# V by two 128x128 products, the output projection in 64x64 tiles, and a new order of the tick

## The diff under test

V is now made by two products with 128x128 operands, after the transposes and into a bank of its own that it shares with the width transform; ScalarE spreads it with four copies in place of two. The output projection takes one row of the strip in each tick, in 64x64 tiles, into columns of the banks of q and k, and the residual is added row by row. In TensorE's tick the values move to the end, and are one tick younger; on VectorE the maximum now comes first and the division last; on ScalarE the exponentials come first and the logarithm and inverse last, and the move of k waits for the move of q. The diff is cut to these parts; left out are the ring of V (8 groups in place of 4), the folding and the squares, which move to other ticks, and the swap of halves that goes with the layout of V.

```diff
-        qkv_banks, score_banks = bank("qkv_banks", 2), bank("score_banks", 2)
+        qk_banks, score_banks = bank("qk_banks", 2), bank("score_banks", 2)
         turn_bank = [bank(f"turn_bank{i}") for i in range(2)]
-        value_bank, out_bank = bank("value_bank"), bank("out_bank")
+        value_bank, yv_bank = bank("value_bank"), bank("yv_bank")
...
-            return (-2, c - 5) if c >= 5 else (-3, c + 3)
+            return (-2, c - 3) if c >= 3 else (-3, c + 5)
...
+        def halves(lo, hi):
+
+            return qk_banks[:].rearrange("p (b n) -> p b n", b=2)[:, :, lo:hi]
...
-            def project(s, c):
+            def project_qk(s, c):
                 if not live(s, -1, c):
                     return
 
-                wait_item(pe, xt_sum, s, -1, NG, NG)
-                wait_item(pe, q_ok, s, -1, NC, c)
+                wait_item(pe, k_ok, s, -1, NC, c)
                 tok = xt[:, (s - 1) % XT, CH * c:CH * (c + 1), :]
                 for i in range(2):
                     for odd in range(2):
                         for ab in range(2):
                             rows, to = slice(64 * ab, 64 * ab + 64), 64 * (ab ^ odd)
                             o = 512 * odd + P * i
-                            nc.tensor.matmul(qkv_banks[to:to + 64, o:o + P], w_qk[rows, i, 64 * ab:64 * ab + 64],
-                                             tok[rows, odd::2, :], start=True, stop=True)
-
-                for pair in range(CH):
-                    for ab in range(2):
-                        for h in range(2):
-                            rows, to = slice(64 * ab, 64 * ab + 64), 64 * h
-                            o = 512 * (ab ^ h) + 2 * P + 2 * HD * pair
-                            last = nc.tensor.matmul(qkv_banks[to:to + 64, o:o + 2 * HD], tok[rows, pair, :],
-                                                    w_v[rows, h].rearrange("p g k -> p (g k)"), start=True, stop=True)
-                last.then_inc(qkv_ps, 1)
+                            last = nc.tensor.matmul(qk_banks[to:to + 64, o:o + P], w_qk[rows, i, 64 * ab:64 * ab + 64],
+                                                    tok[rows, odd::2, :], start=True, stop=True)
+                last.then_inc(qk_ps, 1)
+
+            def project_v(s, c):
+                if not live(s, -1, c):
+                    return
+
+                wait_item(pe, xt_sum, s, -1, NG, NG)
+                wait_item(pe, vd_ok, s, -1, NC, c)
+                if c == 1:
+                    wait_item(pe, y_ok, s, -3, 2, 1)
+                if c == 5:
+                    wait_item(pe, y_ok, s, -3, 2, 2)
+                for q in range(2):
+                    tok = xt[:, (s - 1) % XT, CH * c + 2 * q:CH * c + 2 * q + 2].rearrange("p w n -> p (w n)")
+                    last = nc.tensor.matmul(yv_bank[:, (2 + q) * P:(3 + q) * P], tok, w_v[:], start=True, stop=True)
+                last.then_inc(v_ps, 1)
...
             def project_out(s, c):
-                off, g = ended(c)
-                if g >= NG or not live(s, off):
+                off, r = ended(c)
+                if not live(s, off):
                     return
 
                 wait_item(pe, heads_ok, s, off, NC, NC)
-                wait_item(pe, x1_ok, s, off, NG, g)
-                wait_item(pe, y_ok, s, off - 1, 2, 2)
-                for i in range(GRP):
-                    tok = heads[:, (s + off) % 2, GRP * g + i].rearrange("p w j -> p (w j)")
-                    last = nc.tensor.matmul(out_bank[:, i * P:(i + 1) * P], tok, w_out[:], start=True, stop=True)
+                wait_item(pe, x1_ok, s, off, PS, r)
+                if live(s, -1, c - 1):
+                    wait_item(pe, k_ok, s, -1, NC, c)
+                for i in range(2):
+                    tok = heads[:, (s + off) % 2, 2 * r + i].rearrange("p w j -> p (w j)")
+                    for side in range(2):
+                        for half in range(2):
+                            rows, to = slice(64 * half, 64 * half + 64), slice(64 * side, 64 * side + 64)
+                            o = 512 * (half ^ side) + 3 * P + C * i
+                            last = nc.tensor.matmul(qk_banks[to, o:o + C], tok[rows, to], w_out[rows, rows],
+                                                    start=True, stop=True)
                 last.then_inc(out_ps, 1)
 
             def tick(s, c):
...
                 scores(s, c - 2)
-                values(s, c - 4)
-                if c in (2, 4):
-                    width_transform(s, c // 2 - 1)
-                project(s, c)
                 turn(s, c - 3)
+                project_v(s, c)
                 project_out(s, c)
+                project_qk(s, c)
+                values(s, c - 3)
+                if c in (0, 4):
+                    width_transform(s, c // 4)
...
-            def spread(s, t):
+            def spread_v(s, t):
                 if not live(s, -1, t):
                     return
 
-                wait_item(act, qkv_ps, s, -1, NC, t + 1)
+                wait_item(act, v_ps, s, -1, NC, t + 1)
+                wait_item(act, value_ps, s, -1, NC, t - 7)
+                for odd in range(2):
+                    for h in range(2):
+                        src = yv_bank[64 * odd:64 * odd + 64, 2 * P:4 * P].rearrange("p (q h m k) -> p q h m k", q=2, h=2, k=HD)
+                        dst = v_diag[64 * h:64 * h + 64, t % NC].rearrange("p (q o g) a h k -> p q o (g a) h k", q=2, o=2)
+                        last = nc.scalar.activation(dst[:, :, odd, :, h, :], src[:, :, h], ACT.Copy)
+                last.then_inc(vd_ok, 1)
...
+            def move_k(s, t):
+                if not live(s, -1, t):
+                    return
+
+                wait_item(act, q_ok, s, -1, NC, t + 1)
                 wait_item(act, kh_ok, s, -1, NC, t - 1)
-                part = lambda lo, hi: qkv_banks[:].rearrange("p (b n) -> p b n", b=2)[:, :, lo:hi]
-                nc.scalar.activation(k_sb[:, t % 2].rearrange("p o w n -> p o (w n)"), part(P, 2 * P), ACT.Identity,
+                nc.scalar.activation(k_sb[:, t % 2].rearrange("p o w n -> p o (w n)"), halves(P, 2 * P), ACT.Identity,
                                      bias=b_in[:, 1:2]).then_inc(k_ok, 1)
-                wait_item(act, value_ps, s, -1, NC, t - 3)
-                for h in range(2):
-                    rows = slice(64 * h, 64 * h + 64)
-                    src = part(2 * P, 3 * P)[rows].rearrange("p b (m k) -> p b m k", k=HD)
-                    dst = v_diag[rows, t % 4, :, :, h, :].rearrange("p m a k -> p a m k")
-                    last = nc.scalar.activation(dst, src if h == 0 else src[:, ::-1], ACT.Copy)
-                last.then_inc(vd_ok, 1)
+
...
             def tick(s, c):
-                inverse_sums(s, c - 4)
-                if c in (2, 4) and live(s, -3):
-                    half = c // 2 - 1
-
-                    wait_item(act, y_ps, s, -3, 2, half + 1)
-                    slot = (s - 3) % 2
-                    if half == 0 and s >= 5:
-                        act.wait_ge(y_stored[slot], (s - 3) // 2 * 64)
-                    nc.scalar.activation(width_modes[:, slot, half], out_bank[:, 0:2 * C], ACT.Copy).then_inc(y_ok, 1)
-                spread(s, c)
+                if c % 2 == 1:
+                    square(s, c)
                 exponentials(s, c - 3)
-                if 1 <= c < 5 and live(s, -3):
-                    q = c - 1
-
-                    wait_item(act, x1_ok, s, -3, NG, NG)
-                    wait_item(act, sum_ok, s, -3, NG, q - 1)
-                    nc.scalar.activation(sq[:, q % 2, :], xs[:, (s - 3) % RING, 2 * q:2 * q + 2].rearrange("p r i a c -> p (r i a c)"),
-                                         ACT.Square).then_inc(sq_ok, 1)
+                spread_v(s, c)
+                move_k(s, c)
+                inverse_sums(s, c - 3)
+                if c in (0, 4):
+                    move_modes(s, c // 4)
...
-                wait_item(dve, vd_ok, s, -1, NC, t + 1)
+                wait_item(dve, qk_ps, s, -1, NC, t + 1)
                 nc.vector.tensor_scalar(q_sb[:, t % 4].rearrange("p o w n -> p o (w n)"),
-                                        qkv_banks[:].rearrange("p (b n) -> p b n", b=2)[:, :, 0:P], b_q[:], None,
+                                        halves(0, P), b_q[:], None,
                                         ALU.add).then_inc(q_ok, 1)
 
             def residual(s, c):
-                off, g = ended(c)
-                if g >= NG or not live(s, off):
-                    return
-
-                wait_item(dve, out_ps, s, off, NG, g + 1)
+                off, r = ended(c)
+                if not live(s, off):
+                    return
+
+                wait_item(dve, out_ps, s, off, PS, r + 1)
+                if live(s, -1, c):
+                    wait_item(dve, k_ok, s, -1, NC, c + 1)
                 slot = (s + off) % RING
-                if g == 0:
+                if r == 0:
```

(121 more changed lines are left out.)

## What the kernel has to compute

```python
def _L0_conv_ref(vid, modulator, w_qkv, b_qkv, w_proj, b_proj):
    ...
    x = x.transpose(0, 1, 3, 2, 4, 5).reshape(t * nh * nw, PS * PS, c)
    x = x + modulator[None]
    qkv = jnp.einsum('bnc,dc->bnd', x, w_qkv) + b_qkv
    q, k, v = jnp.split(qkv, 3, axis=-1)
    ...
    attn = jnp.einsum('bhnd,bhmd->bhnm', q, k)
    attn = jax.nn.softmax(attn, axis=-1)
    out = jnp.einsum('bhnm,bhmd->bhnd', attn, v)
    out = out.transpose(0, 2, 1, 3).reshape(B, N, c)
    out = jnp.einsum('bnc,dc->bnd', out, w_proj) + b_proj
    ...
x = x + _L0_conv_ref(_gn(x), L0_conv_modulator, ...)
x = x + _L1_conv_ref(_gn(x), L1_conv_W_real, L1_conv_W_imag)
```

## The kernel as it stood

| | before |
|---|---|
| time, median of 3 runs (lowest to highest) | 3334.81 us (3208.51 to 3442.32) |
| the profiled execution's own time | 3231.63 us |
| its span on the slowest core | 3229.8 us |
| TensorE busy | 2940.3 us, 91% |
| VectorE / ScalarE / GpSimd busy | 2171.5 / 1861.7 / 1477.0 us |
| 800 to 1300 us: TensorE / VectorE / ScalarE busy | 479.04 / 361.01 / 336.97 us of 500 |
| the same stretch: granted TensorE clock | 1.00 |
| 2300 to 2700 us: TensorE busy, granted clock | 394.98 us of 400, 0.87 |
| maximum (L622) / subtraction (L626), mean of one | 1224 / 1224 ns |

### One profiled run, no edit

The page is one execution under the profiler, slowest core; times in us unless marked ns, Lnnn a source line. Parts: engine busy times, 40 slices in busy tenths (PEclk is TensorE's granted clock), DMA queues, the critical chain, the costliest instruction groups (busy, mean ns, idle before and its releaser), DMA issues. The chain is left out here.

```text
span 3229.8 us, 160669 instructions; the slowest of 8 cores (3198.3 to 3229.8 us)
## 1 busy us (share of the span) xinstructions
PE 2940.3 (91%) x71806; PEld 2231.2 (69%) x71806; DVE 2171.5 (67%) x2664; ACT 1861.7 (58%) x4083; POOL 1477.0 (46%) x2052
## 2 busy tenths in 40 slices
PE   8868999999999999999999999999999999943889
PEld 1127777777787777777777777777888788722443
DVE  8966777776777777777767777777667766612454
ACT  5645666666666666666666666666656656601120
POOL 0003555555655555555555555555555555410000
PEclk9989999999999999999999999999889988966665
DMA  9972222222222222222211111111111111073778
GB/s 313 335 234 76 87 91 86 84 83 84 84 84 84 84 83 84 84 83 84 71 58 57 60 56 65 62 58 58 54 47 57 57 57 44 5 202 125 263 254 283
DMA packets 80300, 340.71 MB, mean 105 GB/s; under 512 B 28540, under 2 KB 38332, under 8 KB 42752
## 3 DMA queue, kind: packets, MB, share of 16 engines
q1 hardware_dynamic: 79616, 330.43, 30.2%
HBM read 258.55 MB, written 71.57 MB: 102 GB/s over the span
## 5 line engine op out<-in xcount | busy, mean ns | idle before, releaser
L714 POOL TENSOR_SCALAR k_heads<-k_sb,head_mask 128x256 f32<-128x256 f32 x1024 | 476.9, 478 | 807.8 <-ACT k_sb L573 807.7
L622 DVE TENSOR_REDUCE peak<-score_banks 128x16 f32<-128x1024 f32 x512 | 626.9, 1224 | 143.4 <-PE score_banks L438 126.2
L626 DVE TENSOR_TENSOR shifted<-score_banks,peak 128x1024 f32<-128x1024 f32 x512 | 626.8, 1224 | 17.6
L649 DVE TENSOR_SCALAR q_sb<-qkv_banks,b_q 128x256 f32<-128x256 f32 x512 | 247.8, 484 | 580.1 <-ACT v_diag L580 580.1
L438 PE MATMUL score_banks<-k_heads,q_sb 32*64 32x128 f32 x16384 | 580.8, 278 | 5.2 <-issue 4.2
L561 ACT ACTIVATE log_sum<-value_bank 128x256 f32<-128x256 f32 x512 | 196.6, 384 | 669.0 <-PE value_bank L480 669.0
L454 PE MATMUL turn_bank<-ident,shifted 128*128 128x128 f32 x4096 | 572.5, 284 | 8.5 <-issue 4.6
L550 ACT ACTIVATE probs<-turn_bank 128x512 f32<-128x512 f32 x1024 | 556.1, 594 | 16.4 <-PE turn_bank L454 4.0
L438 PEld LDWEIGHTS score_banks<-k_heads,q_sb 32*64 32x64 f32 x16384 | 453.1, 134 | 82.6 <-issue 51.5
L454 PEld LDWEIGHTS turn_bank<-ident,shifted 128*128 128x128 f32 x4096 | 447.7, 143 | 32.6 <-issue 8.2
L728 POOL TENSOR_TENSOR folded<-xs 128x256 f32<-128x256 f32 x512 | 362.8, 730 | 159.6 <-DVE xs L663 159.6
(11 more groups left out here) (122 smaller groups left out, 2757.1 us busy)
## 6 DMA issues: line engine op xcount, KB each, us to landing
p_x<-in_x SPq DMA_DIRECT2D x64, 1024.0 KB, 7.7
xt<-in_x_t SPq DMA_DIRECT2D x64, 1024.0 KB, 5.0
xs<-in_x SPq DMA_DIRECT2D x64, 1024.0 KB, 5.3
x<-xs SPq DMA_DIRECT2D x32, 1024.0 KB, 4.6
p_x<-x SPq DMA_DIRECT2D x32, 1024.0 KB, 9.7
out<-p_x SPq DMA_DIRECT2D x32, 1024.0 KB, 8.8
wt<-in_w_mix SPq DMA_DIRECT2D x8, 2176.0 KB, 30.1
y<-width_modes SPq DMA_DIRECT2D x128, 18.0 KB
```

The source lines that it names most:

```text
L622: nc.vector.tensor_reduce(peak[:, t % 2, :], rows, axis=AX.X, op=ALU.max).then_inc(peak_ok, 1)
L626: nc.vector.tensor_tensor(shifted[:, t % 2].rearrange("p g w h n -> p (g w h) n"), rows, peak[:, t % 2, :].unsqueeze(2).to_broadcast([P, C ...
L714: last = nc.gpsimd.tensor_scalar(k_heads[:, c % 4, :, :, h, :].rearrange("p o w n -> p (o w) n"), k_sb[:, c % 2].rearrange("p o w n -> p ( ...
```

## Forecast, written ahead of the run

The prediction took a loop over VectorE and ScalarE as the new bound, a tick of about 4.63 us: 0.34 us less over 512 ticks, 175 us off 3231.6, gives about 3055 us, range 2975 to 3185.

## Timing with the edit

The edit saved 7.2% of the run time.

The changed kernel takes 2979.39 us (median of 4 runs, 2971.36 to 3047.31), 0.928 of the time before (95% interval 0.925 to 0.931): 231 us less. One of the four executions had one die at a lower granted clock (0.90 in place of 0.94) and took 3047 us; such executions are left out of the ratios and of the 231 us, so that before counts here with 3208 us and not with its median. The profiled execution took 2979.86 us, its span is 2978.0 us. TensorE is now busy for 2768.1 us (before 2940.3), ScalarE for 1973.6 (1861.7).

What follows compares the result with a forecast made beforehand.

Steps and rivals of the forecast that it cites:

- A loop over VectorE and ScalarE: Pass 2, from one maximum through the division to the next: one turn 4.60 us, taken as bound, tick about 4.63 us.
- TensorE alone would need some 4.4 us: Pass 2's tick after the change, if only TensorE's work held it and the new order covered waits: some 4.4 us.
- V falls from 0.63 to 0.54 us: TensorE's V product per tick: 0.63 us before, an estimated 0.54 us as four passes of the output projection's old shape.
- The output projection falls from 0.54 to 0.32 us: TensorE's output projection per tick: 0.54 us on average before, about 0.32 us as sixteen short 64x64 passes.
- thirty short V passes a tick: TensorE's V product before the change: half of its thirty passes gave the output projection's estimate of about 0.32 us.
- Today's tick is TensorE's work with a few waits: Pass 2 before: tick 4.97 us, TensorE busy about 95%, few waits for exponentials and shifted scores.
- The way to the other side: The loop's five hand-offs add 0.1 us each, nothing overlaps: tick 5.1 us, about 3300 us; slower by over 2%: 0.10.

## Review

### Why the prediction was right, and where it was off

Forecast were 3055 us, 175 less than the 3231.6 us of the profiled execution before. The profiled execution after took 2979.9 us, 252 less. The direction and the new bound held; the gain was too small by almost a third, and the time came out near the lower end of the range, 2975 to 3185. (The "mean tick" is the mean of pass 2's ticks between 1000 and 1960 us, the "undisturbed tick" the mean of the eight successive ones that took least; a "stall" of TensorE is time in which it waited for nothing that the profile shows.)

- *A loop over VectorE and ScalarE becomes the new bound (maximum, subtraction, q move, k move, logarithm, inverse, division).* Right. In the changed kernel the maximum starts every 4.47 us. With three of four sum products and one of two V products left out, TensorE's own work was about 0.25 us a tick shorter, and the kernel still took 2970 us, at the same 4.47 us an undisturbed tick. The size was off: the forecast summed the seven durations to 4.60 and allowed 4.63 us. In the turn that was read, steps overlap by 0.26 us in all, where one engine goes on to its next instruction, which outweighs 0.14 us of gaps between the other steps. That is 0.16 us a tick. Stalls in single ticks, which the forecast left out, put 0.09 us back (mean tick 4.56), so two errors partly cancel, by luck.
- *TensorE alone would need some 4.4 us.* Right in the number: 4.46 us. The terms were others, so this is in part luck: the forecast took 0.31 us off by the products and by implication 0.26 us of waits; the products gave 0.22 us (4.68 to 4.46), waits and stalls 0.31 us.
- *V falls from 0.63 to 0.54 us.* Wrong: the busy time of the short products counts their overlap. From start to start V held TensorE 0.55 us before and 0.54 us after. Set between the q and k tiles and the values, on top of the new order, the two big products even cost 40 us (3170 us against 3130 with the new order and the old products); only behind the transposes, which have the same tile form, do they cost no more than the old ones.
- *The output projection falls from 0.54 to 0.32 us.* Near: 0.28 us, against 0.50 on average from start to start (0.99 us in four ticks of eight). With 128x128 products put back in the changed kernel it took 3070 us, 90 us more. (The forecast spoke of thirty short V passes a tick; the rows have 6432/201 = 32. The 0.32 us does not hang on it.)
- *Today's tick is TensorE's work with a few waits.* The same products in the new order show its own work: 37.4 us a strip, 4.68 us a tick. The other 0.31 us of the mean tick of 4.99 were waits (0.17, covered by the order) and stalls in single ticks (0.14, of which the forecast knew nothing).
- *The way to the other side: five hand-offs between engines at 0.1 us each.* It did not come. The loop goes from engine to engine only twice, from the q move to the k move and from the inverse to the division, and these took 0.04 and 0.03 us.

**The main cause:** pass 2's mean tick fell from 4.99 to 4.56 us, because TensorE lost waits and its work got shorter, until the loop over VectorE and ScalarE held it. No single product brought the gain; it came in three parts. With the new order alone, old products kept, the kernel took 3130 us, 0.973 of the time before (some 88 us): values last and a tick younger give the exponentials time, and TensorE no longer waits for them. V by big products in a bank of its own behind the transposes, with one row of the output projection in every tick, still by 128x128 products, brought it to 3070 us (60 us), though the undisturbed tick stayed at 4.67 to 4.68: what fell is TensorE's stalls, from 15.9 to 3.2 us in 1000. (They are instructions that come late behind a load, as the last part shows.) Fewer instructions go with it (about 11,500 matmuls in 500 us against 14,000), but that they are the reason is argued, not shown: with part of TensorE's work left out, the changed kernel ran about 12,500 matmuls in 500 us and stalled for 15.8 us in 1000. The 64x64 form of the output projection took the undisturbed tick to 4.47, and the time to 2979 us (90 us); there the loop holds it, and the stalls are back at 15.5 us in 1000.

In the profiled executions the mean tick fell by 0.43 us, 219 us over 512 ticks; from the first maximum to the last, pass 2 fell from 2568.0 to 2326.4 us, 242 of the 252 us. The granted clock has little part in this. From 2300 to 2500 us its mean was 0.86 before and 1.00, full speed, after on the slowest core, but only two of the eight cores before fell so, and one that had 1.00 there took 3227.5 us against 3229.8. Why it fell on the two was not tested, nor was how the 60 us between 3130 and 3070 divide between V's form, its own bank and the even spread of the output projection.

### What to carry to other kernels

Take the length of a pipelined step from start to start of its neighbours, not from its busy time, and sum a loop over engines in the same way. Before a matmul form is changed, look at what stands beside it: the same 128x128 products cost 0.20 us a tick between small tiles and nothing behind transposes. When the calls of several engines are put in a new order, write down the loop that they close, since it can be the next bound. Before work is left out to test a bound, work out from start to start what it holds: three of four products side by side were almost no work.

### What the runs showed of the hardware

- A change of tile form costs: q and k in 64x64 tiles held TensorE 0.60 us with a 128x128 product behind them and 0.49 with a 64x64 one. Four 128x128 passes held it 0.64 us between 64x64 and 32-column tiles, 0.54 between transposes and 64x64 tiles, and 0.45 where both neighbours have their own form, as V does in the changed kernel with the output projection by 128x128 products:

```profile
1507.70 1.09 PE L470 MATMUL turn_bank<-ident,shifted 128*128 128x128 f32 x8
1508.63 0.61 PE L439 MATMUL yv_bank<-w_v,xt 128*128 128x128 f32 x4
1509.08 0.61 PE L530 MATMUL qk_banks<-w_out,heads 128*128 128x128 f32 x4
```

  The Trainium skill, *TensorEngine Tiling (Array Packing)*, "Key Properties", says that "Changing tiling mode (not just tile) drains the TensorE"; the traces agree as far as these 0.1 us steps go.
- TensorE's stream of instructions can run dry behind a load: with the 1 MB loads of each strip cut away in the kernel that has only the new order, its stalls ("issue") fell from 15.9 to 2.1 us in 1000 and the time from 3130 to 3072 us, with all instructions kept. The changed kernel still has such stalls (15.5 us in 1000), as here in the middle of a width transform:

```profile
1548.78 0.40 PE L514 MATMUL yv_bank<-folded,fwd_w 128*32 128x128 f32 x5
1550.05 0.63 PE L514 MATMUL yv_bank<-folded,fwd_w 128*32 128x128 f32 x11 [0.88 <-issue]
```

  The instruction queue's own row, 1000 to 2000 us of the changed kernel (packets, MB, share of 16 engines):

```profile
q8 instruction: 210, 3.44, 1.4%
```

  That is 16 KB a packet, one for about 250 of TensorE's matmuls and weight loads. Worked out from the traces: the stalls over 0.25 us stand whole numbers of such blocks apart, of 125 to 126 matmuls each, in every kernel that has more than one of them. In the changed kernel there are 11 between 1000 and 2000 us. Each ends 1.2 to 1.5 us after a packet has landed, and that packet had started 6.3 to 8.8 us after the one before it (median of all: 4.5). In the 5 us ahead of it, loads and stores kept the DMA engines 0.56 to 0.61 busy (0.24 ahead of the average packet). So these stalls are instructions that come late behind a load. The Trainium skill, *Runtime: NRT & Kernel Launch*, "Instruction fetch mechanics", says that instructions are refilled in 16 KiB blocks over a DMA queue and calls the cost of a boundary mostly hidden. The packets agree; the cost is not hidden here once loads share the DMA engines.
- Products side by side in tiles take little more time than one: four sum products of 128x32 held TensorE 0.55 us, a single one at least 0.52.
- ScalarE's four copies of 64x128 took 270 ns each, two of 64x256 took 372: half the size saved a quarter of the time.
